# Statistics as pairs of half-width matmuls, x loaded ahead of the first weights, and logits in three visits

### What is the reference?

```python
# x: (8, 4096, 1024); both blocks see _layernorm(x)
def attn(x):                                # n: 4096 tokens, 8 heads of 16
    xn = x * rsqrt(mean(x * x, -1) + EPS) * norm_weight
    q, k, v = split(einsum('bnc,oc->bno', xn, w_qkv))
    sim = einsum('bhin,bhjn->bhij', l2norm_n(q) * exp(temperature), l2norm_n(k))
    out = einsum('bhij,bhjn->bhin', softmax(sim), v)
    return einsum('bnc,oc->bno', out, w_out)

def branch(Q, K, V, W, U, b):
    prod = einsum('btd,kdr->btkr', Q, V) * cumsum(einsum('btd,kdr->btkr', K, W), axis=1)
    h = gelu(Q @ router_w1.T + router_b1)
    weights = softmax(h @ router_w2.T + router_b2 + expert_bias)
    out = einsum('btkr,kdr->btd', prod * weights[..., None], U) + weights @ b
    return out / n_valid[None, :, None]

def ffn(x):
    Q, K = x @ W_Q.T, x @ W_K.T
    fwd = branch(Q, K, V_fwd, W_fwd, U_fwd, b_fwd)
    inv = branch(Q @ W_inv.T, K @ W_inv.T, V_inv..., U_inv, b_inv)
    return (fwd + alpha * inv) @ W_O.T

x = x + attn(layernorm(x))
x = x + ffn(layernorm(x))
```

### What does the change do?

In the attention stage each chunk's two statistics matmuls become a pair with 64 output columns each, in the two halves of one PSUM bank; the last quarter of a tile's squares moves from ScalarE to VectorE; ScalarE's logarithm works on 64 partitions, and its exponential is done twice, for 64 partitions each. All x tiles stand ahead of U and W_O in the staging order, in the loads, the casts and the list of pieces alike. In the main loop the output groups come four at a time ahead of four router groups, with their bias matmuls behind them instead of ahead; logits 0 and 1 follow the first biases, logits 2 the second; there are eight GELU buffers instead of six; and VectorE adds up the squares of the next tile ahead of the outputs.

```diff
--- before.py
+++ after.py
-BETWEEN = [None, None, ("U", 0), ("U", 1), ("U", 2), ("U", 3), ("WOT", 0), ("WOT", 1)]
-
-
 def _pieces():
     order = []
     for t in range(NT):
         order += [("x", t, 0), ("x", t, 1)]
-        order += [p for p in (BETWEEN[t],) if p]
-    order += [("WOT", q) for q in range(2, 4)]
+    order += [("U", q) for q in range(4)]
+    order += [("WOT", q) for q in range(4)]
...
-    hsb = [at(f"hsb{i}", [128, TILE], BF16, (80 + i) * KB) for i in range(6)]
+    hsb = [at(f"hsb{i}", [128, TILE], BF16, (80 + i if i < 6 else 94 + i) * KB) for i in range(8)]
...
         def a_stats(t):
-            b0 = 2 * (t % 2)
+
+            b = t % 2
             if t >= 2:
                 e.wait_ge(S["a_var"], t - 1)
             for c in range(NCH):
                 if c % 4 == 0:
+                    e.wait_ge(S["a_sq"], 2 * t + c // 4 + 1)
                     cast("x", t, c // 4)
-                i = e.matmul(bank[b0], negid, rch(x16[t % 3], c), start=(c == 0), stop=(c == NCH - 1))
-            i.then_inc(S["a_negm"], 1)
-            for c in range(NCH):
-                if c % 4 == 0:
-                    e.wait_ge(S["a_sq"], 2 * t + c // 4 + 1)
-                i = e.matmul(bank[b0 + 1], invd, rch(xsq, c), start=(c == 0), stop=(c == NCH - 1))
+                if c == 6:
+                    e.wait_ge(S["a_sqv"], t + 1)
+                e.matmul(bank[b][0:64, :], negid[:, 0:64], rch(x16[t % 3], c), start=(c == 0),
+                         stop=(c == NCH - 1), tile_position=(0, 0))
+                i = e.matmul(bank[b][64:128, :], invd[:, 0:64], rch(xsq, c), start=(c == 0),
+                             stop=(c == NCH - 1), tile_position=(0, 64))
             i.then_inc(S["a_msq"], 1)
...
-                i = e.matmul(bank[2][32 * j:32 * j + 32, :], rch(R2b, k, 32), hsb[(16 * s + k) % 6],
+                i = e.matmul(bank[2][32 * j:32 * j + 32, :], rch(R2b, k, 32), hsb[k % 8],
...
-        def out_bias(s, i):
+        def out_bias(s, i, first):
             for j in range(4):
-                k = v_bank(vslot(s, "out", 4 * i + j))
-                e.matmul(bank[k], bO[32 * j:32 * j + 32, i * 128:(i + 1) * 128], wfm[32 * j:32 * j + 32, :],
-                         start=True, stop=False, tile_position=(32 * j, 0))
-
-        def out_group(s, dc):
-            k = 3 + vslot(s, "out", dc) % 4
+                g = vslot(s, "out", 4 * i + j)
+                k = v_bank(g) if first else 3 + g % 4
+                m = e.matmul(bank[k], bO[32 * j:32 * j + 32, i * 128:(i + 1) * 128],
+                             wfm[32 * j:32 * j + 32, :], start=first, stop=not first,
+                             tile_position=(32 * j, 0))
+                if not first:
+                    m.then_inc(S["v_mm"], 1)
+
+        def out_group(s, dc, first):
+            g = vslot(s, "out", dc)
+            k = 3 + g % 4 if first else v_bank(g)
             for kc in range(NCH):
                 if dc == 0:
                     e.wait_ge(S["v_ev"], vslot(s, "wr", kc) + 1)
-                i = e.matmul(bank[k], UO[:, kc * D + dc * 128:kc * D + (dc + 1) * 128], rch(P2, kc),
-                             start=False, stop=(kc == NCH - 1))
-            i.then_inc(S["v_mm"], 1)
+                m = e.matmul(bank[k], UO[:, kc * D + dc * 128:kc * D + (dc + 1) * 128], rch(P2, kc),
+                             start=(kc == 0 and not first), stop=(kc == NCH - 1 and first))
+            if first:
+                m.then_inc(S["v_mm"], 1)
...
-                if jc == 4:
-                    logits(s, 0)
                 if s >= 1 and jc in SPREAD_AT:
                     e.wait_ge(S["wfm"], s)
                     spread(s - 1, SPREAD_AT[jc])
                 if more:
                     for k in PROJ_AT[jc]:
                         proj(s + 1, k)
-            for jc in range(NCH):
+            for half in range(2):
                 if s >= 1:
-                    if jc % 4 == 0:
-                        out_bias(s - 1, jc // 4)
-                    out_group(s - 1, jc)
-                h_group(s, 1, jc)
-                if jc == 0:
+                    for dc in range(4 * half, 4 * half + 4):
+                        out_group(s - 1, dc, False)
+                    out_bias(s - 1, half, False)
+                if half == 0:
+                    logits(s, 0)
                     logits(s, 1)
-                if jc == 4:
+                else:
                     logits(s, 2)
-                if more and jc == 3:
-                    mean(s + 1)
-                if more and jc == 5:
-                    squares(s + 1)
+                for jc in range(4 * half, 4 * half + 4):
+                    h_group(s, 1, jc)
+                    if more and jc == 3:
+                        mean(s + 1)
+                    if more and jc == 5:
+                        squares(s + 1)
...
-            e.tensor_sub(varb, bank[2 * (t % 2) + 1], m2b).then_inc(S["a_var"], 1)
+            e.tensor_sub(varb[64:128, :], bank[t % 2][64:128, :], m2b[64:128, :]).then_inc(S["a_var"], 1)
+
+        def a_sq_tail(t):
+
+            e.wait_ge(S["st_cast"], PIECE[("x", t, 1)] + 1)
+            if t >= 1:
+                e.wait_ge(S["a_msq"], t)
+            part = slice(6 * TILE, NCH * TILE)
+            e.tensor_mul(xsq[:, part], x16[t % 3][:, part], x16[t % 3][:, part]).then_inc(S["a_sqv"], 1)
...
+        a_sq_tail(0)
         a_var(0)
+        a_sq_tail(1)
         for t in range(NT):
             a_qkv(t)
             if t + 1 < NT:
                 a_var(t + 1)
             a_trs(t)
+            if t + 2 < NT:
+                a_sq_tail(t + 2)
...
+            if more:
+                add_squares(s + 1, 0)
+                add_squares(s + 1, 1)
             for dc in range(NCH):
                 if s >= 1:
                     output(s - 1, dc)
-                if more and dc < 2:
-                    add_squares(s + 1, dc)
-                if more and dc == 2:
+                if more and dc == 3:
                     split_squares(s + 1)
...
-                part = slice(h * 2048, (h + 1) * 2048)
+                part = slice(h * 2048, 2048 + h * 1024)
                 e.activation(xsq[:, part], x16[t % 3][:, part], AF.Square).then_inc(S["a_sq"], 1)
         def a_mean_square(t):
-            e.wait_ge(S["a_negm"], t + 1)
+            e.wait_ge(S["a_msq"], t + 1)
             if t >= 1:
-                e.wait_ge(S["a_s"], t)
-            e.activation(m2b, bank[2 * (t % 2)], AF.Square).then_inc(S["a_m2"], 1)
+                e.wait_ge(S["a_s"], 2 * t)
+            e.activation(m2b[64:128, :], bank[t % 2][0:64, :], AF.Square).then_inc(S["a_m2"], 1)
         def a_scale(t):
             e.wait_ge(S["a_var"], t + 1)
-            e.activation(m2b, varb, AF.Ln, bias=epsA, scale=1.0 + EPS_RMS).then_inc(S["a_ln"], 1)
+            e.activation(m2b[64:128, :], varb[64:128, :], AF.Ln, bias=epsA[64:128, :],
+                         scale=1.0 + EPS_RMS).then_inc(S["a_ln"], 1)
             e.wait_ge(S["a_ln"], t + 1)
             if t >= 2:
                 e.wait_ge(S["a_ev"], 3 * (t - 1))
-            e.activation(ssb[t % 2], m2b, AF.Exp, scale=-0.5).then_inc(S["a_s"], 1)
+            for rows in (slice(64, 128), slice(0, 64)):
+                e.activation(ssb[t % 2][rows, :], m2b[64:128, :], AF.Exp, scale=-0.5).then_inc(S["a_s"], 1)
...
-            if n >= 6:
-                e.wait_ge(S["lg_mm"], (n - 6) // 4 + 1)
-            e.activation(hsb[n % 6], bank[n % 2], AF.Gelu,
+            if n >= 8:
+                e.wait_ge(S["lg_mm"], (n - 8) // 4 + 1)
+            e.activation(hsb[n % 8], bank[n % 2], AF.Gelu,
```

More of the change, by code:

```diff
@@ L296, in build_program @@
         "ld_WK", "ld_Wf", "st_in0", "st_in1", "st_in2", "st_in3", "st_in4", "st_in5", "st_cast", "y_in0", "y_in1", "y_in2", "out_st",
-        "consts", "wq_gv", "wq_ga", "wq_mean", "wq_c", "a_negm", "a_msq", "a_sq", "a_m2", "a_var", "a_ln", "a_s",
+        "consts", "wq_gv", "wq_ga", "wq_mean", "wq_c", "a_msq", "a_sq", "a_sqv", "a_m2", "a_var", "a_ln", "a_s",
         "a_qkv", "a_ev", "a_tr", "a_trs", "a_gram", "a_nsq",
@@ L604, in tensor_program @@
             if dc % 4 == 0:
-                out_bias(NT - 1, dc // 4)
-            out_group(NT - 1, dc)
+                out_bias(NT - 1, dc // 4, True)
+            out_group(NT - 1, dc, True)
     def vector_program(e):
@@ L629, in a_var @@
                 e.wait_ge(S["a_ln"], t)
-            e.tensor_sub(varb, bank[2 * (t % 2) + 1], m2b).then_inc(S["a_var"], 1)
+            e.tensor_sub(varb[64:128, :], bank[t % 2][64:128, :], m2b[64:128, :]).then_inc(S["a_var"], 1)
[5 more added lines that the diff above has]
+            e.tensor_mul(xsq[:, part], x16[t % 3][:, part], x16[t % 3][:, part]).then_inc(S["a_sqv"], 1)
         def a_qkv(t):
-            e.wait_ge(S["a_s"], t + 1)
+            e.wait_ge(S["a_s"], 2 * (t + 1))
             for oc in range(3):
@@ L1014, in sync_program @@
             x_load(t)
-        weight_load(*BETWEEN[2])
```

(12 more changed lines are left out.)

### What does the profiler show before the change?

How to read it: one execution, slowest core, us unless ns; L and a number is a source line. 1 busy time by engine, 2 the same in 40 slices (tenths; PEclk the granted TensorE clock), 3 DMA queues, 4 the chain that set the end, 5 groups by cost and what they waited for, 6 DMA issues and landing times.

```text
span 903.7 us, 12651 instructions; the slowest of 8 cores (899.8 to 903.7 us)
## 1 busy us (share of the span) xinstructions
PE 880.5 (97%) x4345; PEld 392.4 (43%) x4345; DVE 422.6 (47%) x624; ACT 264.7 (29%) x400; POOL 273.9 (30%) x223
## 2 busy tenths in 40 slices
PE   3999999999999999999999999999999999999987
PEld 1444444444444444444444444444444444444432
DVE  2333334223322566546736636654673655551472
ACT  3676322421113514222330521332143052122100
POOL 2555520000001653450352443246044344400000
PEclk9999999999999999999999999999999999999998
DMA  8999977067232000130030013013002101001102
GB/s 266 296 336 343 327 193 112 1 103 131 45 107 83 1 1 1 53 134 1 25 134 29 1 70 117 1 48 140 1 24 83 81 1 71 24 1 47 47 0 94
DMA packets 14029, 80.72 MB, mean 89 GB/s; under 512 B 2832, under 2 KB 3472, under 8 KB 7952
## 3 DMA queue, kind: packets, MB, share of 16 engines
q1 hardware_dynamic: 12240, 68.87, 21.4%
q0 software_dynamic: 1728, 11.04, 7.4%
HBM read 74.17 MB, written 16.78 MB: 101 GB/s over the span
## 4 chain that ended last, share of the span: by engine, by line
PE 96%; DMA 2%; DVE 1%; issue 0%; SPq 0%; ACT 0%; POOL 0%; DVEq 0%; ACTq 0%; POOLq 0%
PE pb L515 25%; PE pb L479 25%; PE pb L385 20%; PE pb L538 13%; PE pb L340 5%; PE pb L329 2%; PE pb L324 2%; DMA AvFI<-xT 2%; PE pb L495 1%; PE pb L489 1%; PE pb L545 1%; PE pb L530 1%; PE pb L523 1%; PE pb L311 0%; DVE P L761 0%
## 5 line engine op out<-in xcount | busy, mean ns | idle before, releaser
L967 ACT ACTIVATE hsb<-pb,r1bS 128x512 bf16<-128x512 f32 x128 | 87.9, 687 | 217.3 <-PE pb L479 217.2
L538 PE MATMUL pb<-P,UO 128*128 128x512 bf16 x512 | 122.9, 386 | 0.0
L515 PE MATMUL pb<-yn,R1Tb 128*128 128x512 bf16 x512 | 120.9, 379 | 0.2 <-DVE P L761 0.2
L515 PE MATMUL pb<-yn,AvFI 128*128 128x512 bf16 x512 | 121.0, 379 | 0.0
L479 PE MATMUL pb<-yn,AhF 128*128 128x512 bf16 x512 | 120.3, 379 | 0.4 <-ACT hsb L967 0.3
L479 PE MATMUL pb<-yn,AhI 128*128 128x512 bf16 x512 | 120.5, 379 | 0.0
L811 DVE TENSOR_TENSOR ybuf<-ybuf,pb 128x512 f32<-128x512 f32 x64 | 43.9, 686 | 139.3 <-PE pb L538 139.3
L744 DVE TENSOR_TENSOR_SCAN cumS<-onesCol,carry,pb 128x512 f32<-128x512 f32 x56 | 71.7, 1280 | 58.0 <-PE pb L515 58.0
L1124 POOL TENSOR_TENSOR yn<-ybuf,accM 128x512 bf16<-128x512 f32 x56 | 68.9, 1268 | 79.4 <-ACT accM L986 73.1
L1128 POOL TENSOR_TENSOR yn<-yn,ssb 128x512 bf16<-128x512 bf16 x56 | 63.1, 1168 | 45.2 <-ACT ssb L954 45.2
L479 PEld LDWEIGHTS pb<-yn,AhI 128*128 128x128 bf16 x512 | 49.9, 98 | 60.4 <-issue 0.5
(11 more groups left out here) (180 smaller groups left out, 908.3 us busy)
## 6 DMA issues: line engine op xcount, KB each, us to landing
ybuf<-xT SPq DMA_DIRECT2D x8, 2048.0 KB, 8.1
outT<-ybuf SPq DMA_DIRECT2D x32, 512.0 KB, 2.6
AhI<-xT SPq DMA_DIRECT2D x6, 1024.0 KB, 20.3
AvFI<-xT SPq DMA_DIRECT2D x5, 1024.0 KB, 13.8
AhF<-xT SPq DMA_DIRECT2D x5, 1024.0 KB, 16.6
AvFI<-R1T SPq DMA_DIRECT2D x4, 1024.0 KB, 16.9
AvFI<-U SPq DMA_DIRECT2D x2, 1024.0 KB, 18.9
AhF<-U SPq DMA_DIRECT2D x2, 1024.0 KB, 16.6
```

The source lines that it names most:

```text
L515: i = e.matmul(bank[k], w[:, c * KR + (kc % 4) * 128:c * KR + (kc % 4 + 1) * 128], rch(yn[s % 2], c), start=(c == 0), stop=(c == NCH - 1))
L538: i = e.matmul(bank[k], UO[:, kc * D + dc * 128:kc * D + (dc + 1) * 128], rch(P2, kc), start=False, stop=(kc == NCH - 1))
L967: e.activation(hsb[n % 6], bank[n % 2], AF.Gelu, bias=r1bS[:, k % 8:k % 8 + 1]).then_inc(S["gelu"], 1)
```

### How fast was the old version?

| | us |
|---|---|
| runs of the kernel before | 905.42, 990.2, 1085.78 |
| the profiled execution, its time | 905.23 |
| span of its cores | 899.8 to 903.7 |
| TensorE matmuls, busy on the slowest core | 880.5 (97%) |
| VectorE busy | 422.6 (47%) |
| ScalarE busy | 264.7 (29%) |
| GpSimd busy | 273.9 (30%) |
| mean granted TensorE clock of the cores | 0.996 to 1.000 of full |

### Faster or slower?

The kernel needs nearly the same time, 0.48% less.

| | before | after |
|---|---|---|
| time, median, us | 905.4 and 905.9 (two runs) | 901.17 (901.10 to 901.31, four runs) |
| ratio to before, 95% interval | | 0.9952, 0.9939 to 0.9965 |
| spans of the eight cores, us | | 895.6 to 899.6 |
| TensorE matmuls, busy on the slowest core, us | | 860.8 |
| VectorE, ScalarE, GpSimd busy, us | | 425.7, 263.4, 274.2 |

The kernel got 0.5% faster, about 4.3 us. Some executions of any of these kernels run in a slower state, here at 934 us and more, and all times, ratios and spans compare the others.

What follows compares the result with a forecast made beforehand. TensorE was taken to bound both places changed: 905.4 us less 10 in the attention stage and 3 in the main loop gives 892 us, range 886 to 901.

Steps and rivals of the forecast that it cites:

- The pairs: Attention stage: 64-column matmul pairs run side by side, so TensorE needs about 1.5 us less per tile, 7.8 us.
- The pace of a tile: Attention stage: TensorE's 7.8 us plus 0.3 us allowed gives 8.1 us, 1.2 us less per tile.
- the 8.1: Attention stage: estimated time of one tile in us, against 9.31 us before.
- the allowance of 0.3 us: Attention stage: added to TensorE's 7.8 us because ScalarE's 7.0 us without any hand-over is so close.
- The part of the forecast for the first tile, 1 us: Attention stage: about 1 us gained at the first tile, part of the 10 us over eight tiles.
- The transfers: Before the fold: x, early weights, U and half of W_O at 342 GB/s arrive some 5 us before needed.
- the 10 us: Attention stage: total gain over eight tiles, 1.2 us less per tile with about 1 us at the first.
- The main loop: Six visits to small tiled matmuls per tile become three; seven tiles save about 4 us, first loses 1; net 3 us.
- The loss in the first tile: Main loop: the first tile has no output groups to hide the GELU behind and loses 1 us.
- VectorE's sums of the squares ahead of the outputs: Main loop: these sums have slack, since the banks are wanted 14 us later.
- The forecast's way to a slower kernel: Pairs run one after the other and the fold waits about 6 us for W_O: 909 us; slower given 0.04.

### Why was the prediction wrong: a loop through two banks, and a queue's tail right behind it?

The main cause: the attention stage gave 2.1 us where 10 were forecast, because the chain that empties a PSUM bank became longer and TensorE waited for it in every tile. The QKV multiplication of a tile has three groups of matmuls, q, k and v, which alternate between two PSUM banks. So v's group needs q's bank, and VectorE empties that only when the tile's scale is there. With the change v's group waits 1.0 us for it, and a tile takes 8.97 us, where the forecast had 8.1 and the kernel before took 9.30. With a third PSUM bank for these groups the wait was gone, a tile took 8.03 us and the stage ended 7.1 us earlier. But the time moved by only 0.3 us, to 900.9, until two small transfers at the tail of the staged loads, the attention mask and w_out, were moved forward too; then it fell from 901.2 to 895.8 us.

- **The pairs (forecast: the two sums of a chunk run side by side, and TensorE's work per tile falls from 9.3 to 7.8 us): right.** Both matmuls of a pair start together, and eight pairs take about 1.75 us. With a third bank and only one of the two half-height exponentials, TensorE set the pace and the tile took 7.80 us.
- **The pace of a tile (forecast: 8.1 us, as TensorE's 7.8 plus 0.3 us for hand-overs, since ScalarE's work and its wait for the variance come to 7.0 us without any): this step failed.** It compared what each engine does in a tile, took the longest and allowed 0.3 us for everything between them; 1.2 us were lost there (8.97 against 7.8). With two banks no engine is full. From the end of the statistics over the mean square, the variance, the logarithm, two exponentials and q's eviction it takes 4.8 us, and TensorE has only the transposes and two QKV groups to do meanwhile. Before, the same chain took 3.5 us and ended 0.2 us before it was needed. The forecast named both additions, the second exponential (0.64 us) and the mean square behind both sums, but counted them as ScalarE's work and not as length of the chain. With one exponential left out most tiles took 8.30 us.
- **That a tile took 8.03 us with a third bank is no confirmation of the 8.1.** The limit there is ScalarE's turn, which the forecast had put at 7.0 us: ScalarE was busy for 6.76 us of such a turn, not 6.3, and waited 0.96 us for the variance, not 0.67. That the allowance of 0.3 us brought the forecast to nearly the same number is luck.
- The part of the forecast for the first tile, 1 us, came as stated: the first QKV matmul starts 0.97 us earlier. Of the other 9 us 1.2 were left.
- The Trainium skill (Perfetto Trace Analysis, Identifying Performance Opportunities) says that the same gap coming back on the engine that should be saturated can mean too little PSUM or SBUF for the next tile. The trace agrees: a gap of about 1.0 us came back in every tile and went with one more bank. The Trainium skill (TensorEngine Tiling (Array Packing), PSUM Bottleneck) says that tiling speeds up TensorE but not the emptying of PSUM. The trace agrees in part: the eviction of q took 0.69 us before and after, but what grew was the chain ahead of it, from 3.5 to 4.8 us with the eviction.
- **The transfers (forecast: with all of x ahead of them, U and half of W_O are there some 5 us before the fold stage needs them, which multiplies U with W_O first and W_Q behind that): wrong.** At the start that the forecast gave the fold, 10 us earlier than before, that is at 86.4 us, they would have come just in time: the cast of W_O's second quarter ends at 86.3 us. The sum took 342 GB/s throughout, where the first two slices of 22.5 us moved 253 and 301, and its 24 MB are units of 1024 KB, 25 million bytes. With a third bank and one exponential, which brought the fold to 86.0 us, six of the eight cores waited 0.8 to 2.9 us for W_O.
- **What lies behind these transfers was missed.** The mask lands near 116 us wherever it is loaded last. With a third bank alone the fold started at 87 us, VectorE waited 10 us for the mask and TensorE 5.3 us behind VectorE, and the lower clock behind that wait cost some 2 us more. W_Q's fold began at 123.65 us after the change and at 124.07 with the third bank. So with the loads in this order the 10 us could not have reached the end, however short the attention stage.
- **x ahead of the weights: its worth was not in the sum.** With the weights put back between the x tiles, and the rest of the change kept, the kernel took 905.4 us, as long as before: the attention stage ended 1.2 us later than before the change, though the main loop kept its gain. A tile's 3.15 million bytes need 9.2 to 9.9 us at the 318 to 342 GB/s of that run. So the new order is the condition under which the pairs gain anything.
- **The main loop (forecast: net 3 us): right in kind, too large.** The seven tiles behind the first gained 3.2 us together, 0.43 us each but for the last, against 4; the first tile lost 1.2 us, against 1. The net is 2.0 us. The forecast counted 0.2 us of switching for each of the three visits to small tiled matmuls (biases and logits) that a tile saves. As read from the trace, two of the three visits left are joint ones, biases and logits together, and a joint visit switches once more inside, from the biases' row tiles (0.32 us for four matmuls instead of 0.22) to the logits' column tiles: 0.4 us saved instead of 0.6. The loss in the first tile is two waits for the GELU, as forecast (timeline of TensorE after, main loop, tile 0):

```profile
298.43 0.40 PE L487 MATMUL pb<-hsb,R2b 128*32 128x512 bf16 x4 [0.60 <-ACT hsb L986]
...
306.83 0.40 PE L487 MATMUL pb<-hsb,R2b 128*32 128x512 bf16 x4 [0.55 <-ACT hsb L986]
```

- **VectorE's sums of the squares ahead of the outputs (forecast: they have slack): right.** No wait of TensorE in a later tile comes from them, and each of the six tiles behind the first gained the same 0.43 us.
- The forecast's way to a slower kernel, pairs that run one after the other and a fold that waits for W_O, did not happen. Its second half showed only when the stage was made faster still.

Left open: the shares of the main loop are read from the trace, and no run took them apart. With a third bank and the mask and w_out loaded early, four cores lose 1.5 to 1.7 us to the lower clock on top of their wait for W_O; what the kernel would take with W_O in time was not run.

### What carries over to other kernels?

When an engine at its limit is relieved, don't take the next-longest sum of busy times as the new pace: follow one buffer, here a PSUM bank, round its loop from writer to last reader and back, and add up the chain in it. An edit that lengthens such a chain by moving work behind a later event costs what it adds less the slack that was there (here 1.3 us and 0.2, for a wait of 1.0). Before counting on an earlier stage end, look up when the last transfers of the queue land: here a 64 KB load, issued at the end of 32 MB, landed near 116 us, and in the runs that loaded it there W_Q's fold started no earlier than 122.6 us (medians of the cores), whatever the attention stage gained.

### What did the runs show of the hardware that I had not expected?

- A half-height ScalarE instruction is no cheaper: with 512 columns the exponential on 64 partitions took 628 ns (after), on 128 partitions 631 ns (before).
- The mask, 64 KB, landed 15.5 us after its issue, about as long as the 1024 KB pieces of the weights ahead of it in the same queue (15.6 to 16.8 us in the median). w_out, which is larger but was issued by GpSimd behind the last cast of these pieces, at 118.7 us, landed in 5.0 us (tile view of the mask in the kernel after):

```profile
L1056 SPq DMA_DIRECT2D maskS<-mask x1: 448/448/448, 101.4 to 101.4; - x1
...
DMA to landing us min/median/max: 15.5/15.5/15.5
```

- VectorE's square of the last quarter, which the change moved there, took 0.69 us in each tile of the kernel after in which GpSimd was not casting, and up to 2.4 us beside a cast (first line core 6, the others core 1, where that tile took 9.43 us instead of 8.95):

```profile
61.05 0.69 DVE L642 TENSOR_TENSOR xsq<-x 128x1024 bf16<-128x1024 bf16 x1
...
78.86 1.89 POOL L1079 CAST Ub<-AvFI 128x2048 bf16<-128x2048 f32 x1 [1.22 <-DMA AvFI<-U]
78.93 2.36 DVE L642 TENSOR_TENSOR xsq<-x 128x1024 bf16<-128x1024 bf16 x1
```

- Behind a wait of TensorE of 5.3 us, after a long stretch at the full clock, the granted clock was at its lower level, half of the full 2.4 GHz: it was 0.54 from 120 to 124 us, and the eight matmuls behind the wait took 3.57 us, where eight take 1.89 us (timeline of TensorE with a third PSUM bank for the QKV groups, fold of U with W_O):

```profile
119.26 3.57 PE L383 MATMUL pb<-WOTb,Ub 128*128 128x512 bf16 x8 [5.26 <-DVE UO L678]
```

- The length of such a wait alone does not tell whether the clock falls: with a third bank and the mask loaded early, one core waited 2.9 us for w_out and kept the full clock, and another waited 2.1 us and did not.
